# When an expert tile's row slot and parameter slot are given back to the loads

## The diff under test

The gate and the token number of a tile are copied from its rows into a small buffer `gi` (two slots), right after the sum of row and bias, and a new semaphore `s_rr` then tells SyncE that the row slot is free. The parameter slot is free when the output rows are ready (`s_yo`). Output and scatter-add read `gi`. VectorE's wait for the scatter-adds of the tile before last moves ahead of the sum.

```diff
+        gi = [carve(4).rearrange("p (a c) -> p a c", a=2) for _ in range(2)]
...
+        s_rr = sem("xrow_read")
...
                 if m is None or s is None or beyond(s, NT - 3):
                     return
-                sp.wait_ge(s_add, added(s))
+                sp.wait_ge(s_rr, s)
                 load_rows(first_row(s + 3), (j + 3) % NB, halves(s + 3) if isinstance(s, int) else 2)
+                sp.wait_ge(s_yo, s)
                 load_gb(s + 3, (j + 3) % NB)
...
                     r, w = r0[p], halves(m)
+                    if not first(m, 2):
+                        dve.wait_ge(s_add, added(m - 1))
                     tt(r[:, 0:w], xrow[o][:, 0:w, 0:N], gb[o][:, 2:3, :].broadcast_to([P, w, N]), ALU.add)
+                    dve.tensor_copy(gi[p][:, 0:w, 0], xrow[o][:, 0:w, N])
+                    dve.tensor_copy(gi[p][:, 0:w, 1].bitcast(I32), xrow[o][:, 0:w, N + 1].bitcast(I32)).then_inc(s_rr, 1)
                     dve.drain()
...
-                    if not first(m, 2):
-                        dve.wait_ge(s_add, added(m - 1))
                     for a in range(w):
-                        last = ts(yo[p][:, a, :], r[:, a, :], xrow[o][:, a, N:N + 1], None, ALU.mult)
+                        last = ts(yo[p][:, a, :], r[:, a, :], gi[p][:, a, 0:1], None, ALU.mult)
                     last.then_inc(s_yo, 1)
...
-                        pool.indirect_dma_start(out=out, out_offset=bass.IndirectOffsetOnAxis(xrow[o][:, a, N + 1:N + 2].bitcast(U32), 0),
+                        pool.indirect_dma_start(out=out, out_offset=bass.IndirectOffsetOnAxis(gi[p][:, a, 1:2].bitcast(U32), 0),
                                                 in_=yo[p][:, a, :], in_offset=None, compute_op=ALU.add).then_inc(s_add, 16)
```

## The computation

```python
logits = x_flat @ router_w
gate_vals, gate_idx = jax.lax.top_k(logits, TOP_K)
gate_w = jax.nn.softmax(gate_vals, axis=-1)
...
h = jax.nn.gelu(jnp.einsum('nd,edf->enf', x_flat, w1) + b1[:, None, :], approximate=False)
out = jnp.einsum('enf,efd->end', h, w2) + b2[:, None, :]
res = x_flat[None, :, :] + out
mu = jnp.mean(res, axis=-1, keepdims=True)
var = jnp.mean(jnp.square(res - mu), axis=-1, keepdims=True)
normed = (res - mu) * jax.lax.rsqrt(var + LN_EPS)
expert_out = normed * gamma[:, None, :] + beta[:, None, :]
y = jnp.einsum('end,ne->nd', expert_out, gates)
```

## The kernel as it stood

| | before |
|---|---|
| time, median of 3 | 834.83 us |
| the profiled execution's own time / its span | 837.63 / 835.7 us |
| TensorE (PE) busy | 736.1 us, 88% |
| VectorE (DVE) busy | 592.4 us, 71% |
| ScalarE (ACT) busy | 424.4 us, 51% |
| GpSimd (POOL) busy | 240.5 us, 29% |
| chain that ended last | PE 46%, issue 31%, POOL 8%, DVE 7%, DMA 5% |
| PE busy in 460 to 740 us | 280.0 of 280 us, granted clock 1.00 |
| PE busy in 740 to 780, 780 to 800, 800 to 836 us | 34.09 of 40, 13.31 of 20, 20.19 of 36 us |

### Its profile

One profiled execution on the slowest core, in us unless ns is written; L12 is line 12 of the kernel. 1 busy time (PEld: TensorE's weight loads), 2 busy tenths in 40 slices (PEclk: granted clock), 3 DMA queues, 4 the chain that ended last, 5 costly groups with the idle time before them and its releaser, 6 DMA issues.

```text
span 835.7 us, 19527 instructions
## 1 busy us (share of the span) xinstructions
PE 736.1 (88%) x5289; PEld 612.5 (73%) x5290; DVE 592.4 (71%) x1925; ACT 424.4 (51%) x1063; POOL 240.5 (29%) x234
## 2 busy tenths in 40 slices
PE   1759999999999999931989999999999999998772
PEld 1646777777777777721779899998998899986562
DVE  6943788878888888864367777777777777776453
ACT  2415555555565556411645556666555555564450
POOL 4300022222233222233023333333333333333222
PEclk9879999999999999975899999999999999999887
DMA  9000233322323342215724565555454555446441
GB/s 329 22 27 1 75 93 113 99 88 88 101 91 108 105 121 93 89 55 176 96 41 76 83 89 88 88 79 87 82 86 84 85 85 84 78 88 88 66 65 20
DMA packets 59447, 73.40 MB, mean 88 GB/s; under 512 B 4945, under 2 KB 48977, under 8 KB 59281
## 3 DMA queue, kind: packets, MB, share of 16 engines
q1 hardware_dynamic: 44928, 53.77, 28.0%
q0 software_dynamic: 13392, 18.10, 12.3%
q10 hardware_dynamic: 1088, 1.07, 0.4%
HBM read 48.24 MB, written 24.68 MB: 87 GB/s over the span
## 4 chain that ended last, share of the span: by engine, by line
PE 46%; issue 31%; POOL 8%; DVE 7%; DMA 5%; DVEq 1%; POOLq 1%; ACT 0%; SPq 0%; ACTq 0%
PE bank L562 21%; PE bank L579 21%; POOL xbuf L1157 7%; PE bank L535 2%; DMA o<-work 2%; DVE work L754 2%; DMA o<-wlo_x,work 1%; DMA wlo_x<-xin 1%; DVE work L730 1%; DMA work<-xbuf 1%; POOL work L1192 0%; POOL work L1145 0%; PE bank L415 0%; DVE work L1109 0%; PE bank L460 0%
## 5 line engine op out<-in xcount | busy, mean ns | idle before, releaser
L698 ACT ACTIVATE work<-bank,cst 128x256 bf16<-128x256 f32 (+1 forms) x312 | 156.3, 501 | 173.7 <-PE bank L562 173.7
L579 PE MATMUL bank<-whi,work 128*128 x1136 | 194.6, 278 | 6.7 <-issue 4.9
L562 PE MATMUL bank<-wlo_x,whi 128*128 128x256 bf16 (+1 forms) x1248 | 195.3, 266 | 0.1
L562 PE MATMUL bank<-wlo_x 128*128 128x256 bf16 (+1 forms) x624 | 162.2, 266 | 0.0
L579 PE MATMUL bank<-wlo_x,work 128*128 x568 | 157.6, 277 | 0.0
L699 ACT ACTIVATE bank<-bank,cst 128x256 f32<-128x256 f32 (+1 forms) x312 | 149.9, 480 | 0.0
L1085 DVE TENSOR_TENSOR work<-bank,work 128x512 bf16<-128x512 f32 (+1 forms) x156 | 96.3, 639 | 55.2 <-ACT bank L699 55.0
L579 PEld LDWEIGHTS bank<-whi,work 128*128 128x128 bf16 x1136 | 112.3, 100 | 23.9 <-issue 9.5
L562 PEld LDWEIGHTS bank<-wlo_x,whi 128*128 x1248 | 117.6, 99 | 15.2 <-issue 0.4
L496 PE MATMUL bank<-work 128*128 128x256 f32 x384 | 90.5, 386 | 0.0
L1192 POOL TENSOR_TENSOR work<-work,mvh 128x2 f32<-128x2 f32 (+1 forms) x39 | 31.9, 817 | 195.8 <-DVE work L1103 172.8
(11 more groups left out here) (199 smaller groups left out, 1179.7 us busy)
## 6 DMA issues: line engine op xcount, KB each, us to landing
work<-ebc SPq DMA_DIRECT2D x39, 384.0 KB, 7.0
work<-wall SPq DMA_DIRECT2D x48, 256.0 KB, 3.1
work<-xbuf SPq DMA_DIRECT2D x35, 260.0 KB, 2.7
wlo_x<-xin SPq DMA_DIRECT2D x4, 1024.0 KB, 11.5
cst<-wall SPq DMA_DIRECT2D x16, 256.0 KB, 3.2
o<-wlo_x SPq DMA_DIRECT2D x16, 256.0 KB, 2.2
cst<-pack SPq DMA_DIRECT2D x1, 2033.0 KB, 13.3
xbuf<-pad ACTq DMA_DIRECT2D x4, 260.0 KB, 3.9
```

What stands on the lines that cost most here:

```text
L562: last = pe.matmul(hp, wt[:, col:col + P], xt[q][:, d, 0:w], start=(n == 0), stop=(n == 5))
L579: last = pe.matmul(bank[6 + a][:, 0:N], ht[p][:, c, a * P:(a + 1) * P], wt[:, col:col + N], start=(n == 0), stop=(n == 3 * FC - 1))
L698: act.activation(hhi[q][:, c, 0:w], hp, ACT.Gelu, bias=b)
```

## On the chip

The kernel now needs 3.3% more time.

The changed kernel takes 862.32 us (median of 4, 859.88 to 863.69), the kernel before took 834.79 us beside it. The ratio is 1.0328, with a 95% interval of 1.0300 to 1.0356: slower by 27.5 us. The profiled execution has a span of 861.5 us, against 835.7 us before.

A forecast was written before the change was run, and what follows sets the result against it. TensorE was taken to bound the full tiles, GpSimd's scatter-add chain the tail and, after the change, the full tiles; 28 us lost, less 4 us slack and 7 us tail gain, made 17 us slower: 852 us, range 827 to 868 us.

The forecast's parts named there:

- TensorE bounds the full tiles, and the scatter-add's chain would take over: Full tiles, 422 to 751 us: TensorE sets 10.9 us a tile before; GpSimd's scatter-adds set 12.0 us after; slower had chance 0.67.
- the parameter load, about 0.8 us behind the output rows: SyncE's 384 KB load per tile: starts at 571.0 instead of 568.00 us, together with that tile's scatter-adds.
- 5.2 us: Full tiles, GpSimd: estimated time from the end of the second scatter's instruction to the next power, with a 1.8 us lead.
- 4.1 us were free: Full tiles, GpSimd: time the scatter may take to land after its instruction ends, from 574.33 to 578.45 us.
- The forecast 12.0 us a tile: Full tiles after the change: pace set by the scatter chain, instead of 10.9 us.
- about 28 us for 28 tiles: Full tiles: total loss predicted from the slower scatter chain, before 4 us of slack is taken off.
- its own 1.1 us a tile: Full tiles: amount by which the estimated 5.2 us landing exceeds the 4.1 us allowed.
- 4 us of slack: Full tiles: time before TensorE feels the slower scatter chain, taken off the 28 us loss.
- The tail would gain 7 us: Last seven half tiles, 763.63 to 826.38 us: rows no longer wait for scatters, 7 us saved.
- The copies and the moved wait cost nothing: VectorE: two 128x2 copies per tile, 0.2 us each, fall into TensorE's multiplying; the moved wait is over by then.
- the lead: Time the parameter load starts ahead of the scatter: 4.8 us before, 0.6 us in the tail, 1.8 us predicted after.

## Looking back

### Why the prediction was right

The main cause of the measured outcome is the parameter load that starts together with the scatter-adds of a tile. They land 7.1 us after their issue instead of 4.4 us (medians), the power that opens the next tile's chain on GpSimd waits for that, and the 28 full tiles from the fourth on take 11.77 us each instead of 10.90 us: 24.3 of the 25.8 us between the spans of the two profiled executions. With the parameters alone moved ahead the kernel took 863.25 us, as much as the whole change; with the rows alone moved ahead it took 829.2 us; with the copies and the moved wait alone, 834.11 us beside 833.43 us.

- *TensorE bounds the full tiles, and the scatter-add's chain would take over.* Right. TensorE was busy for 80.00 of 80 us from 460 to 540 us before and for 76.60 us after. The new limit is one round of GpSimd's chain: 3.1 us from the power to the first scatter-add, 1.9 us to the second, and 6.7 us until it has landed and the next power starts.
- *What matters is the parameter load, about 0.8 us behind the output rows and so beside the scatter-adds.* Right. It was issued at 570.58 us, 0.01 us behind the first scatter-add. With both loads early but the wait for the landing moved from the power to the next scatter-add, equally late landings (median 6.9 us) cost nothing: 822.6 us, 10.85 us a tile.
- *The landing would leave 5.2 us between the end of the scatter-add's instruction and the power, where 4.1 us were free.* Right in size: from the issue of the second scatter-add to the power, 29 powers took 6.68 us on average, which is 5.1 us after an instruction of 1.55 us. The forecast 12.0 us a tile was 0.2 us too long. The sum then counted about 28 us for 28 tiles, where its own 1.1 us a tile makes 31; measured were 24.3 us.
- *TensorE would feel it only after 4 us of slack.* This step failed, though the slack had the size that was forecast. TensorE was busy for 54.00 of 54 us from 424 to 478 us and first waited when a power was 4.3 us later than before. But the sum took these 4 us off the time, and the time follows GpSimd's chain, not TensorE: the powers were late from the third tile on, and none of it was given back. The first three tiles already lost 2.9 us (37.3 us instead of 34.4 us), which the sum did not have.
- *The tail would gain 7 us.* This term was mis-sized: it gained 1.6 us (61.2 instead of 62.8 us). The rows did come in time: TensorE's waits for them in the tail, 10.2 us before, are gone. But the parameter loads lie beside the tail's scatter-adds too: there four powers waited 5.46 to 6.88 us behind the scatter-add, and only the last three, after the last load, 2.2 to 2.6 us. In the tail's seven powers the waits for landings rose from 20.3 to 28.6 us, while those for VectorE fell from 12.0 to 2.6 us. Even the 1.6 us are not sure: with the copies and the moved wait alone, and both loads as before, the profiled tail took 59.0 us. With a third of the parameter bytes the tail took 51.3 us, and with the wait moved to the scatter-add 48.6 us.
- *The copies and the moved wait cost nothing.* Right: 0.23 and 0.17 us for the two copies, and a ratio of 1.0011 (0.9991 to 1.0032) with them alone.

The forecast of 852 us was 10 us short of 862.32 us. Between the spans, the slack (4 us), the first three tiles (2.9 us) and the tail (5.4 us) were 12 us too hopeful, and the 28 us for the full tiles 3.7 us too much: that the errors partly cancelled was luck. What was least sure was whether the landing would miss its 4.1 us at all: when only a third of the parameters (128 KB) was loaded from the same start, it did not, so the lead alone doesn't decide.

### What to carry to other kernels

A load that is given its buffer earlier doesn't only arrive earlier: look at what its transfer then lies beside, and whether a wait in a chain that repeats every tile depends on that. Compare the time from issue to landing with the room that the consumer leaves (here 5.7 us from the second issue to the power); a chain that is about 1 us from being the limit (4.4 us of 5.7 us) becomes it without any engine doing more work. Slack counts only for the chain that has it: TensorE's 4 us did not shorten GpSimd's chain. And where a wait orders only two transfers, put it ahead of the second transfer, not ahead of the arithmetic that leads to it: that alone turned 862 us into 823 us here.

### What the runs showed of the hardware that was not expected

In these runs, how late the scatter-adds land goes with the lead of the 384 KB load ahead of the first one: with a lead of 4.4 us (565.18 and 569.59 us, rows alone early) the median is 3.9 us, with 2.9 us (568.00 and 570.88 us, the kernel before) 4.4 us, and with none 6.9 to 7.1 us. The view of busy times by stretch shows the transfer in the changed kernel (columns: stretch, length, busy time of PE, PEld, DVE, ACT and POOL with counts, granted clock, DMA share, GB/s):

```profile
572.00:573.00 1.00, 0.21 (x2) 0.00 (x0) 1.00 (x3) 0.00 (x0) 0.69 (x2) 1.00 0.41 86
573.00:574.00 1.00, 0.97 (x9) 0.89 (x10) 0.83 (x4) 0.00 (x0) 1.00 (x1) 1.00 0.43 87
574.00:575.00 1.00, 1.00 (x11) 0.89 (x10) 0.84 (x4) 0.34 (x1) 0.03 (x1) 1.00 0.41 75
575.00:576.00 1.00, 1.00 (x12) 0.90 (x10) 0.83 (x3) 1.00 (x4) 0.00 (x0) 1.00 0.85 100
576.00:577.00 1.00, 1.00 (x12) 0.90 (x10) 0.93 (x3) 1.00 (x4) 0.00 (x0) 1.00 1.00 170
577.00:578.00 1.00, 1.00 (x12) 0.90 (x10) 0.02 (x1) 1.00 (x4) 0.00 (x0) 1.00 1.00 206
```

and in the kernel before:

```profile
571.00:572.00 1.00, 1.00 (x11) 0.94 (x10) 0.37 (x2) 1.00 (x4) 1.00 (x1) 1.00 0.39 89
572.00:573.00 1.00, 1.00 (x11) 0.89 (x10) 0.61 (x1) 1.00 (x4) 0.70 (x2) 1.00 0.35 84
573.00:574.00 1.00, 1.00 (x12) 0.89 (x10) 0.62 (x2) 0.86 (x3) 1.00 (x1) 1.00 0.79 91
```

In the rows ahead of the rise, the parameter load moves 75 to 89 GB/s at a share of 0.35 to 0.43, and the scatter-adds are held up all the same, so a small share of busy DMA engines is no sign of room. In the kernel before, the share rises at 573 us, 2.1 us after the first scatter-add's issue. In the changed kernel it stays at the load's own level until 575 us, 4.4 us after that issue. The view of the DMA queues by window tells whose packets these are. In the changed kernel GpSimd's queue (`q0 software_dynamic`), which in this stretch carries only the scatter-adds, moves no packet from 567 us until 575.3 us, 4.75 us after the first issue (4.5 to 5.5 us in five neighbouring tiles); meanwhile SyncE's queue (`q1 hardware_dynamic`) moves 277 packets from 571 to 575 us, about 0.28 MB of the load's 0.39 MB. In the kernel before GpSimd's first packets come 2.0 us after the issue, in 572.88 to 573.13 us, and with a third of the parameter bytes after 2.0 us as well. So the delay of the landing, 2.7 us by the medians, lies ahead of the first packet.

The Trainium skill, page "DMA: Bandwidth & Descriptors", section "Issuing engines are not separate DMA queues", states that DMAs of different engines run on the same 16 DMA engines and interleave with each other. That they share them agrees with the trace, in which a load of SyncE's delays GpSimd's scatter-adds (medians of 4.4 and 7.1 us). That they interleave agrees only from 575.3 us on (39 packets of GpSimd's queue and 64 of SyncE's in 575 to 576 us); for the 4.75 us before, the trace shows packets of SyncE's queue alone, and the measurement decides. What keeps GpSimd's packets back is not shown: in the kernel before, they start while the load still runs.

The rows' slack was shorter than "three tiles ahead" sounds: in the kernel before, a row load issued at 577.32 us is used by the transposes at 582.12 us. With the parameters alone early the rows followed the late landings, and TensorE waited for them, 6.2 us in 460 to 760 us.
